# Recommendation tower on one core: merged table, pair factors by way of a DRAM scratch, layer 0 in float32, layer 2 and the top layers per turn

### Which function is being tuned?

```
e  = stack([tbl_f[ids[:, f]] for f in range(39)], axis=1)      # (512, 39, 16)
xk = e
for W in (f0, f1, f2):                                          # (39*39,128), (128*39,128), (128*39,128)
    z   = einsum('bfd,bgd->bfgd', e, xk).reshape(b, 39 * g, d)
    xk  = einsum('bpd,pm->bmd', z, W); outs.append(xk)
h = concat([sum(concat(outs, 1), -1), dense_ctx], 1)            # (512, 400)
y = relu(relu(h @ W_top1 + b1) @ W_top2 + b2) @ W_top3
```

### Which lines change?

The 39 tables are joined into one; a gather brings, for 117 partitions (39 fields x 3 sample blocks), one slot of a group, eleven gathers a group. The group's rows are written twice to a DRAM scratch ordered by field, and two kinds of reads bring them back: `a3`, each field on three partitions, and `z`, seven tiles with the partner fields, which VectorE multiplies in place. Layer 0 is one float32 product per pair tile, without a split. The row factors are float32 transposes of `a3`. Layer 2 and the top layers run after each turn on 128 samples; everything is unrolled. A PSUM bank `aux` is used in turn by the transposes, S, layer 2 and the top layers, in the order of `AUX`.

```diff
+COPIES = 3
+KP = COPIES * NF
+SLOTS = (GB + COPIES - 1) // COPIES
+PAIRS = [(0, 1), (1, 3), (3, 5), (5, 7)]
+Z_AFTER = (1, 3, 5, 7)
+L0_AT = (11, 14, 17, 20, 23, 26, 29)
+CHI_AFTER = 18
+CLO_AFTER = 12
+R_AT, R_OUT_AFTER = 5, 3
+L2_AT, Z2_AFTER = 13, 7
+H1_AT, H1_AFTER = 16, 9
+GATHERS = (range(0, 3), range(3, 6), range(6, 9), range(9, SLOTS))
...
+        @block.sync
...
+            for g in range(NG):
+                u = g % 2
+                sp.wait_ge(gathered[u], (g // 2 + 1) * SLOTS * 16)
+                for i in range(COPIES):
...
+                    sp.dma_start(to, src).then_inc(x_out, 16)
+                if g >= 2:
+                    sp.wait_ge(l0_mm, g - 1)
+                    sp.wait_ge(aux_mm, AUX["R", g - 2] + 1)
+                sp.wait_ge(x_out, (g + 1) * COPIES * 16)
+                sp.dma_start(a3[:, u, :], x_rows(g, 0, COPIES, 0)).then_inc(a3_in[u], 16)
+                for c, (lo, hi) in enumerate(PAIRS):
+                    for j in range(lo, hi):
+                        sp.dma_start(z[:, u, j, :],
+                                     x_rows(g, COPIES * j, COPIES, 1)).then_inc(b_in[u][c], 16)
...
+        @block.gpsimd
...
+            gather(0, range(SLOTS))
...
+            gather(1, range(SLOTS))
...
+            for t in range(NT):
+                tile(t)
+                if t // GT + 2 < NG:
+                    gather(t // GT + 2, GATHERS[t % GT])
...
+        @block.vector
+            def pair_products(g, c):
+                u, (lo, hi) = g % 2, PAIRS[c]
+                if c == 0:
+                    dve.wait_ge(a3_in[u], (g // 2 + 1) * 16)
+                dve.wait_ge(b_in[u][c], (g // 2 + 1) * (hi - lo) * 16)
+                nc.vector.tensor_tensor(z[:, u, lo:hi, :], z[:, u, lo:hi, :],
+                                        a3[:, u, :].rearrange("p (o c) -> p o c", o=1).broadcast_to([KP, hi - lo, GC]),
+                                        ALU.mult).then_inc(z_done, 1)
...
+            for t in range(NT):
+                g, n = divmod(t, GT)
+                for k in range(len(DVE_Q)):
+                    fused(t, k)
+                    at = n * len(DVE_Q) + k
+                    if g + 1 < NG:
+                        for c in range(len(PAIRS)):
+                            if at == Z_AFTER[c]:
+                                pair_products(g + 1, c)
...
+                halve(t)
...
+        @block.tensor
...
+            def row_major(g):
+                u = g % 2
+                pe.wait_ge(a3_in[u], (g // 2 + 1) * 16)
+                if g:
+                    pe.wait_ge(aux_out, AUX["R", g])
+                for i in range(GT):
+                    ins = nc.tensor.matmul(aux[:, i * KP:(i + 1) * KP], a3[:, u, i * P:(i + 1) * P], ident,
+                                           start=True, stop=True, is_transpose=True, skip_group_check=True)
+                ins.then_inc(aux_mm, 1)
+            def contract0(g, j):
...
+                ins = nc.tensor.matmul(cur0_ps[:, :], w0_sb[:, j * H:(j + 1) * H], z[:, g % 2, j, :],
+                                       start=(j == 0), stop=(j == NJ - 1))
...
+            for t in range(NT):
+                g, n = divmod(t, GT)
+                turn = g // TG - 1 if g % TG == 0 and g else None
+                for q in range(NQ):
+                    contract1(t, q)
+                    at = n * NQ + q
+                    if g + 1 < NG:
+                        if at == R_AT:
+                            row_major(g + 1)
+                        for j in range(NJ):
+                            if at == L0_AT[j]:
+                                contract0(g + 1, j)
+                    if turn is not None:
+                        if at == L2_AT:
...
+                            layer2(turn).then_inc(aux_mm, 1)
...
+                if t:
+                    contract_d(t - 1)
```

More of the change, by code:

```diff
@@ L37 @@
 NF = 39
+F1 = NF + 1
 D = 16
@@ L40 @@
 H = 128
-B8 = P // D
+TB = P // D
+NT = B // TB
 GT = 4
-NG = B // (B8 * GT)
-TG = P // (B8 * GT)
+NG = NT // GT
+GB = GT * TB
+GC = GT * P
+TG = P // GB
 NTURN = NG // TG
[L46 to L54, removed]
+COPIES = 3
+KP = COPIES * NF
+SLOTS = (GB + COPIES - 1) // COPIES
+SHIFTS = NF // 2 + 1
+NJ = (SHIFTS + COPIES - 1) // COPIES
+ROWS = 2 * NF
 FQ = 4
@@ L98 @@
-NC_CONST = C_SELX + F1
+C_MASK, C_ID = 0, TB
+NC_CONST = C_ID + P
+PAIRS = [(0, 1), (1, 3), (3, 5), (5, 7)]
[3 more added lines that the diff above has]
+CLO_AFTER = 12
+SUM_AFTER = 14
+R_AT, R_OUT_AFTER = 5, 3
+L2_AT, Z2_AFTER = 13, 7
+H1_AT, H1_AFTER = 16, 9
+H2_AT, H2_AFTER = 22, 13
+Y_AT, Y_AFTER = 26, 15
+GATHERS = (range(0, 3), range(3, 6), range(6, 9), range(9, SLOTS))
+W1_PARTS = [(0, 10), (10, 20), (20, 30), (30, 39)]
+WARM = 24
 def fields(q):
     return range(FQ * q, min(FQ * q + FQ, NF))
[L105 to L134, removed]
@@ L137, with pieces, piece @@
[L137 to L145, removed]
+def pieces(g):
+    return [(0, 1), (1, GT)] if g == 0 else [(0, GT)]
+def piece(g, i):
+    return i + 1 if g == 0 else len(pieces(0)) + g
@@ new lines, in aux_order @@
+def aux_order():
+    order = [("R", 0)]
+    for t in range(NT):
+        g, n = divmod(t, GT)
+        turn = g // TG - 1 if g % TG == 0 and g else None
+        if n == 0 and g + 1 < NG:
+            order.append(("R", g + 1))
+        if n == 1 and turn is not None:
+            order += [("L2", turn), ("H1", turn)]
+        if n == 2 and turn is not None:
+            order += [("H2", turn), ("Y", turn)]
+        if t:
+            order.append(("S", t - 1))
+    return {x: i for i, x in enumerate(order + [("S", NT - 1)])}
@@ L187, in build @@
[L187 to L190, removed]
+        w0a_st = stage[0:KP, 0:NJ * H]
+        w0b_st = stage[0:KP, NJ * H:2 * NJ * H]
+        w0_sb = sb("w0_sb", [KP, NJ * H])
+        cst = sb("cst", [P, NC_CONST])
+        mask = cst[:, C_MASK:C_MASK + TB]
+        ident = cst[0:KP, C_ID:C_ID + KP]
+        idx_raw = sb("idx_raw", [KP, 2, NG * SLOTS], I32)
+        idx = sb("idx", [KP, NG * SLOTS], I32)
@@ L215, in build @@
         w0_in = sem("w0_in")
-        w1_in = sem("w1_in")
+        w1_in = [sem(f"w1_in{i}") for i in range(len(W1_PARTS))]
         w2_in = sem("w2_in")
         top_in = sem("top_in")
[L219 to L226, removed]
+        idx_done = sem("idx_done")
+        ones_set = sem("ones_set")
+        gathered = [sem(f"gathered{i}") for i in range(2)]
+        x_out = sem("x_out")
+        a3_in = [sem(f"a3_in{i}") for i in range(2)]
+        b_in = [[sem(f"b_in{i}_{c}") for c in range(len(PAIRS))] for i in range(2)]
         w0_done = sem("w0_done")
@@ L266, in build @@
+        tail_mm = sem("tail_mm")
+        tail_out = sem("tail_out")
         y_out = sem("y_out")
         block = ctx.enter_context(nc.Block())
[L270 to L296, removed]
+        def bank(t, q):
+            return ring[:, (t * NQ + q) % NR, :]
@@ L299, in _, with col, x_rows @@
+        def col(t):
+            return (t % (TG * GT)) * TB
+        def x_rows(g, first, n, step):
+            a = x_dram[g, :, :]
+            return bass.AP(tensor=a.tensor, offset=a.offset + first * GC, ap=[[GC, NF], [step * GC, n], [1, GC]])
         @block.sync
         def _(sp):
[L301 to L303 removed]
@@ L339, in tile @@
+            def tile(t):
+                u, (g, n) = t % 2, divmod(t, GT)
                 v = prod[:, u, :, :]
-                pool.wait_ge(xr_done, xr_count)
-                if not isinstance(t, int) or t >= 2:
-                    pool.wait_ge(s_mm, t + (START - 1))
+                pool.wait_ge(aux_out, AUX["R", g] + 1)
+                if t >= 2:
+                    pool.wait_ge(aux_mm, AUX["S", t - 2] + 1)
                 nc.gpsimd.tensor_tensor(
                     xbd[:, u, :, :],
-                    xr[:, s, :].rearrange("p (f o) -> p f o", o=1).broadcast_to([P, F1, B8]),
-                    mask[:, :].rearrange("p (o b) -> p o b", o=1).broadcast_to([P, F1, B8]),
+                    xr[:, g % 2, n, :].rearrange("p (f o) -> p f o", o=1).broadcast_to([P, F1, TB]),
+                    mask.rearrange("p (o b) -> p o b", o=1).broadcast_to([P, F1, TB]),
@@ L357, in tile @@
                 nc.gpsimd.tensor_tensor(cur1[:, u, :], v[:, 0, :], v[:, 1, :], ALU.add).then_inc(cur1_done, 1)
[L359 to L364, removed]
-            def rest(gi):
-                n = NF - FRONT
-                return [range(FRONT + min(n * i // GATHER_TILES, n), FRONT + min(n * (i + 1) // GATHER_TILES, n))
-                        for i in range(GT * gi, GT * gi + GT)]
@@ L382, in _ @@
-            pool.wait_ge(idx_in, 32)
-            pool.wait_ge(e2_done, 1)
-            gather(range(FRONT))
-            tile(0, 0, 1)
-            with pool.Fori(0, NTURN - 2) as turn:
-                for gi in range(TG - 1):
-                    body(turn * TG + gi, rest(gi))
-                pool.wait_ge(e2_done, turn + 2)
-                pool.wait_ge(idx_in, turn * 16 + 48)
-                body(turn * TG + TG - 1, front)
```

(322 more changed lines are left out.)

592 lines of the change are left out of this document (118 added, 474 removed).

### What does the profiler show before the change?

How to read it: one execution, slowest core, us unless ns; L and a number is a source line. 1 busy time by engine, 2 the same in 40 slices (tenths; PEclk the granted TensorE clock), 3 DMA queues, 4 the chain that set the end, 5 groups by cost and what they waited for, 6 DMA issues and landing times.

```text
span 754.9 us, 12906 instructions
## 1 busy us (share of the span) xinstructions
PE 672.4 (89%) x2843; PEld 516.0 (68%) x2843; DVE 577.4 (76%) x1452; ACT 531.8 (70%) x1799; POOL 503.1 (67%) x482
## 2 busy tenths in 40 slices
PE   0028999988998999998998999889999999999998
PEld 0024887766786878776786877667875788888863
DVE  2203999988897899999897999887970799999810
ACT  0202888886886888887887888867870788889912
POOL 7876488889568688987488888884360255555720
PEclk9999999999999999999999999998999999999999
DMA  9400000000000000000000000000000000002000
GB/s 264 99 7 7 3 3 3 2 4 4 1 3 5 3 3 2 3 2 3 0 3 6 3 3 2 3 2 0 1 1 0 2 0 0 0 0 74 1 1 0
DMA packets 10007, 9.90 MB, mean 13 GB/s; under 512 B 3650, under 2 KB 6658, under 8 KB 9955
## 3 DMA queue, kind: packets, MB, share of 16 engines
q1 hardware_dynamic: 3698, 5.55, 2.7%
q0 software_dynamic: 4992, 1.29, 1.6%
q10 hardware_dynamic: 1264, 2.56, 1.2%
HBM read 9.38 MB, written 0.00 MB: 12 GB/s over the span
## 4 chain that ended last, share of the span: by engine, by line
POOL 42%; PE 36%; issue 18%; DVE 1%; ACT 1%; DMA 1%; POOLq 1%; ACTq 0%; DVEq 0%
POOL e_sb L331 16%; POOL prod L353 8%; POOL prod L350 7%; PE ring L745 7%; PE ring L746 7%; PE ring L747 7%; POOL prod L355 5%; PE cur_ps L760 5%; POOL xbd L343 4%; PE ring L771 2%; POOL cur L357 2%; PE ring L754 2%; PE ring L718 1%; PE ring L865 1%; PE cur_ps L732 1%
## 5 line engine op out<-in xcount | busy, mean ns | idle before, releaser
L407 ACT ACTIVATE prod<-ring,xr 128x128 f32<-128x128 f32 x1472 | 418.4, 393 | 44.9 <-PE ring L747 42.6
L602 DVE SCALAR_TENSOR_TENSOR prod<-ring,xr,prod 128x128 f32<-128x128 f32 x1024 | 283.2, 342 | 58.1 <-ACT prod L407 49.9
L745 PE MATMUL ring<-w1hi,chi 128*128 128x512 f32 (+1 forms) x640 | 261.6, 409 | 2.0 <-DVE prod L602 1.1
L746 PE MATMUL ring<-w1lo,chi 128*128 128x512 f32 (+1 forms) x640 | 250.6, 391 | 0.0
L747 PE MATMUL ring<-w1hi,clo 128*128 128x512 f32 (+1 forms) x640 | 249.8, 390 | 0.0
L331 POOL DMA_INDIRECT e_sb<-tbl,idx x156 | 178.1, 1142 | 49.4 <-issue 39.7
L350 POOL TENSOR_TENSOR prod<-prod 128x512 f32<-128x512 f32 x64 | 91.5, 1430 | 150.9 <-DVE prod L613 150.9
L745 PEld LDWEIGHTS ring<-w1hi,chi 128*128 128x128 f32 x640 | 121.6, 190 | 40.6 <-ACT prod L407 4.1
L746 PEld LDWEIGHTS ring<-w1lo,chi 128*128 128x128 f32 x640 | 121.7, 190 | 26.3
L747 PEld LDWEIGHTS ring<-w1hi,clo 128*128 128x128 f32 x640 | 121.2, 189 | 26.4
L353 POOL TENSOR_TENSOR prod<-prod 128x512 f32<-128x512 f32 x64 | 90.9, 1420 | 8.6 <-POOL prod L350 7.0
(11 more groups left out here) (73 smaller groups left out, 581.4 us busy)
## 6 DMA issues: line engine op xcount, KB each, us to landing
e_sb<-tbl,idx POOLq DMA_INDIRECT x156, 2.6
xt<-w_top SPq DMA_DIRECT2D x1, 768.0 KB, 4.7
prod<-consts SPq DMA_DIRECT2D x1, 600.0 KB, 3.9
z<-w_top SPq DMA_DIRECT2D x1, 512.0 KB, 5.1
prod<-w0a SPq DMA_DIRECT2D x1, 448.0 KB, 7.4
prod<-w0b SPq DMA_DIRECT2D x1, 448.0 KB, 9.0
idx<-ids SPq DMA_DIRECT2D x4, 19.5 KB, 1.6
a<-w_top SPq DMA_DIRECT2D x1, 32.0 KB, 4.6
```

The costliest lines, as they stand in the source:

```text
L407: ins = nc.scalar.activation(prod[:, s % 2, FQ * k + i, :], ring[:, b, i * H:(i + 1) * H], ACT.Copy, scale=xr[:, s, f:f + 1])
L602: ins = nc.vector.scalar_tensor_tensor(out=v, in0=ring[:, b, i * H:(i + 1) * H], scalar=xr[:, s, f:f + 1], in1=v, op0=ALU.mult, op1=ALU.add)
L745: nc.tensor.matmul(o, chi[:, c], w1hi[:, w], start=True, stop=False)
L746: nc.tensor.matmul(o, chi[:, c], w1lo[:, w], start=False, stop=False)
```

### What were the times without the change?

| | before |
|---|---|
| time, median of 3 runs | 759.24 us (758.68 to 767.88) |
| profiled execution: its time from first to last instruction (span); no other time of it is given | 754.9 us |
| busy PE / DVE / ACT / POOL | 672.4 / 577.4 / 531.8 / 503.1 us |
| first layer-1 product starts | 74.39 us |
| last S but one to the end of the span | 717.24 to 754.9 us |
| granted PE clock, whole span | 0.989 |
| granted PE clock, 500 to 510 us, 510 to 520 us | 0.95, 0.71 |

### What happened to the run time?

Run time went up by 18.9%.

| | before | after |
|---|---|---|
| time, median | 758.96 us (757.07 to 767.88, 4 runs) | 901.08 us (899.86 to 903.57, 4 runs) |
| ratio | | 1.189, 95% interval 1.185 to 1.193 |
| profiled execution: span | 754.9 us | 901.7 us (903.57 us timed) |
| start: to the first layer-1 product | 74.4 us | 42.0 us |
| middle: from there to the last S but one | 642.9 us (to 717.24) | 831.8 us (to 873.85) |

The account below looks back on a forecast made before the run. TensorE was taken to set the pace before; the change adds stops for late factors. Start 36 + 36 + 14 groups x 49 + 29 + 45 + tail 24 = 856 us, with lowered clock 862 us; range 828 to 905 us.

Parts of the forecast that it names:

- the factors come back 16 us into the tile and TensorE stands still for 12 us: Next group's transposes: sums end 8.2 us into the tile, gathers, write and read follow; TensorE stops 12 us in 14 groups.
- VectorE stands at the same load: VectorE also stops at the load of the late factors; no separate size was given.
- some lowered clock after the holes: TensorE's clock after its stops: lowers enough to take the forecast from 856 to 862 us.
- the us of late sums: Each of 14 groups: one us for late sums, included in the group's 49 us.
- The group of 49 us: Each of 14 middle groups: about 36.1 us of work, a 12 us TensorE stop and a us of late sums.
- TensorE's own work hardly shrinks: TensorE per group: seven float32 products replace 27 short ones, 6.0 us plus 0.8 us of transposes; about 36.1 us needed.
- the 36 put for it: Start: 11 gathers instead of 39 lead to the first layer-1 product at about 36 us instead of 74.4.
- the 24: Tail: falls from 37.7 to about 24 us.
- the time would be about 677 us if the data came in time: Whole kernel: factors back before TensorE reaches the transposes, groups at 36 us, about 677 us; chance of faster 0.07.

### Why was the prediction right, and where it was short?

**The main cause: the data of the next group come back too late for its place in two in-order queues.** The gathers that complete a group's factors stand on GpSimd behind the sums of the last tile before. From there they go through a gather, a write to the DRAM scratch and a read back, while TensorE reaches the transposes of these factors after six banks of the next tile and VectorE reaches the first pair product in the same tile. The kernel went from 759.0 to 901.1 us, and the profile shows 14 stops of TensorE at the transposes, 181.5 us in all. With nothing changed but the gathers, issued two tiles earlier, the kernel took 715.4 us instead of 901.1, and 1.7 us of these waits were left. That is below the kernel before (ratio 0.947), so neither the way by the scratch, nor the 42.8 MB that all transfers of the kernel move, nor the float32 layer 0 makes the change slow.

**The step that said the factors come back 16 us into the tile and TensorE stands still for 12 us was right.** One stop that was followed shows 17.0 us from the first product of the tile (298.41 us) to the landed read (315.45 us), and the mean stop was 13.0 us. Its parts had been sized from the trace of before: in this stop the sums end 6.9 us into the tile where 8.2 was put, and the rest of the way was longer, 10.1 us for the last two gathers, the write and the read, where about 8 was put. The Trainium skill, "DMA: Bandwidth & Descriptors", section "Anatomy of one DMA — SWDGE (gpsimd) path", puts about 2 us of fixed cost on a transfer that GpSimd issues, most of it the receipt of the write; the trace has somewhat more, 2.69 us from issue to landing for this gather and 2.5 us in the median. The write to DRAM and the read back, which SyncE issues and that section does not treat, took 1.68 and 3.38 us.

**The step that said VectorE stands at the same load was right, and it matters.** With the transposes alone moved behind the arrival of the data the kernel still took 877.9 us: TensorE then waited 139.8 us for VectorE's pair products, and VectorE 212.9 us for the reads.

**The step that was mis-sized: 862 us instead of 901, because 6 us in all were put for "some lowered clock after the holes".** After each stop TensorE ran for some 6 us at 1.2 GHz, products 0.43 us apart instead of 0.23. With 52 products that nobody reads put into each stop, so that the clock stayed up while the data came as late as before, the kernel took 871.6 us: the half clock cost 29.5 us, 23.5 more than was put. The stop itself was a us longer than the 12 us forecast, 13 us over 14 groups; the start and the tail were 6 and 4 us longer. With the 23.5 us this makes 47 us. Against them stands the us of late sums that was put in each of the 14 groups: in the trace of after TensorE waits for no sum there (its only wait between 60 and 880 us outside the 14 stops is 0.4 us), so 14 us were put for nothing. Some 6 us stay open. The group of 49 us came out at 51.0 to 52.0 where no turn's layer 2 falls into it: three transposes in a row start at 315.49, 367.46 and 418.99 us. So 901 us lies in the range of 828 to 905 us, 4 us under its end, partly by luck: the clock was put too low and the late sums too high, and the two errors partly cancel. A stop of TensorE is paid twice here, once standing and once running slowly behind it. The Trainium skill, "TensorE: Matmul & The Clock Gate", section "HAM oscillation — how this bites in real kernels", describes stops on transfers that leave the array cold; here the fallen clock was measured at 0.54 in the 6.6 us behind a stop.

**That TensorE's own work hardly shrinks was right.** In the kernel with the gathers two tiles earlier a group that nothing holds takes 36.1 us, as forecast against some 39 before, and the middle, from the first layer-1 product (39.08 us) to the last S but one (684.77 us; S is the product that closes a tile), takes 645.7 us; before it took 642.9. Both middles hold other work: three turns of layer 2 and the top layers now, layer 2 of 384 samples before. Its gain of 42 us lies in the start (39.1 against 74.4 us) and the tail (27.8 against 37.7 us). ScalarE and VectorE are relieved of the splits (531.8 to 465.0 and 577.4 to 492.1 us busy in the change as measured), and nothing comes of it. The start came out 6 us longer than the 36 put for it, the tail 4 us longer than the 24.

**That the time would be about 677 us if the data came in time** was the alternative. Its terms add up to about 675. With the gathers two tiles earlier the kernel took 715.4 us: TensorE still loses 20.7 us at the S products, and the start and the tail are 3 and 4 us longer than put. Each of the sixteen waits of S ends 0.1 us behind GpSimd's last sum of that tile; GpSimd carries the gathers between the sums and is 75% busy there. So the trace puts these waits on GpSimd, though no run took work off it to show this. Some 10 us of the difference were not followed.

### What carries over to other kernels?

Where a value takes a trip over several engines and transfers, write down the time at which its last piece starts and the place at which each in-order queue first needs it; double buffering does not help if the last piece is issued one tile before its use. Move the producer ahead by the length of the trip before moving a consumer: moving one consumer only hands the stop to the next queue. Count a stop of TensorE with the slow products behind it.

### What was not expected of the hardware?

The price of the half clock after a 12.5 us stop: about 6 us of products at 1.2 GHz each time, 29.5 us in all over 14 stops. Filled with products, the same stop left the clock up, and a page of the profile that shows TensorE 95% busy belonged to a kernel that was 15% slower than before: the busy share alone would have hidden the cause.

In the kernel with the earlier gathers, three of GpSimd's 64 equal last sums took 3.1 us where the median is 0.46 us, and the three longest waits of S stand behind them. Why these three were slow no run shows.
